# Moving 52 of 416 attribute gathers ahead of the second graph pass, and halving a staging ring, in a four-layer GNN kernel

### Which function is being tuned?

```python
# L1: per edge, el from src and er and x from dst, summed over src
e = el[src] + er[dst]
e = jnp.exp(jax.nn.leaky_relu(e, negative_slope=0.2))
rowsum = jax.ops.segment_sum(e, src, num_segments=N)
w = e / jnp.maximum(rowsum, EPS)[src]
heads = [jax.ops.segment_sum(w[:, hd:hd + 1] * x[dst], src, num_segments=N) for hd in range(H)]
...
# L2, twice
m = jax.ops.segment_sum(xt[src], dst, num_segments=n) * Binv[:, None]
out = jax.ops.segment_sum(m[dst], src, num_segments=n) * Dinv[:, None]
...
# L3
src = node_in[edge_src]
s0 = src[:, :MUL]
s1 = src[:, MUL:].reshape(-1, MUL, 3)
a0 = edge_attr[:, 0:1]
a1 = edge_attr[:, 1:4]
...
messages = msg_ang * msg_rad
agg = jax.ops.segment_sum(messages, edge_dst, num_segments=node_in.shape[0])
...
x = _layernorm(x + _L0_gnn_ref(x, edge_index, ...), axis=-1)
x = _layernorm(x + _L1_gnn_ref(x, ...), axis=-1)
x = _layernorm(x + _L2_gnn_ref(x, edge_index, ...), axis=-1)
x = _layernorm(x + _L3_gnn_ref(x, edge_attr_4, edge_attr_10, ...), axis=-1)
```

### What was edited?

Three things. GpSimd issues the attribute gathers of the first 52 columns (EARLY) as soon as the layers are done, ahead of the X1T gathers, and the other 364 where all 416 were. The ring of turned blocks, AMT, has 4 places where it had 8, and lies behind COUNTS where it lay in the free space of the large buffer. Its stores signal semaphores of their own (am_out, one per place), and the v rows kept for the second half of a layer have theirs (v_kept); before, both shared one set.

```diff
--- before.py
+++ after.py
@@ -44,7 +44,7 @@
 FIRST = 16512
 HOT = 12
 LAG = 9
-AMRING = 8
+EARLY = 52
 
 
 class Signal:
@@ -321,8 +321,7 @@
     assert o_S + W * 512 + 512 <= o_h and o_left + RIGHT * 640 + 400 + 1280 <= o_sm
 
     COUNTS = view(o_S, 4, 896)
-    AMT = view(o_big + 256, AMRING, 4, 128)
-    assert 256 + AMRING * 512 <= o_ring - o_big
+    AMT = view(o_S + 3584, 4, 4, 128)
     RS1 = ACC[:, :, 256:260]
     TA = view(o_S, 2, 5, 256)
     b1_1 = view(o_sm + 256, 64)
@@ -464,12 +463,7 @@
     fetched = [Landed(nc, f"fetched{k}") for k in range(4)]
     tables_out = [Landed(nc, f"tables_out{k}") for k in range(2)]
     ordered = [Landed(nc, f"ordered{k}") for k in range(KS)]
-    kept = [Landed(nc, f"kept{k}") for k in range(AMRING)]
-
-    def am_kept(f):
-        k = f % AMRING
-        return kept[k]((2 * len(range(k, G, 5)) if k < 5 else 0) + f // AMRING + 1)
-
+    v_kept = [Landed(nc, f"v_kept{k}") for k in range(5)]
 
     group_in = [Landed(nc, f"group_in{k}") for k in range(VRING)]
     GROUP_IN = {name: n * (G // VRING) for n, name in enumerate(("k0", "v0", "k1", "v1", "l1"))}
@@ -481,6 +475,7 @@
     table_clear = Landed(nc, "table_clear")
     counted = [Landed(nc, f"counted{k}") for k in range(4)]
     left_in = [Landed(nc, f"left_in{k}") for k in range(RIGHT)]
+    am_out = [Landed(nc, f"am_out{k}") for k in range(4)]
     y_out = [Landed(nc, f"y_out{k}") for k in range(4)]
     fin = Landed(nc, "fin")
 
@@ -650,12 +645,12 @@
                 load_places(i)
             for i in range(G):
                 SY.wait_ge(*gathered(f"k{l}", i))
-                SY.dma_start(VE[i], KV[:, i % 5, :, 256:512]).then_inc(kept[i % 5].sem, 16)
+                SY.dma_start(VE[i], KV[:, i % 5, :, 256:512]).then_inc(v_kept[i % 5].sem, 16)
                 if i + 6 < G:
                     load_places(i + 6)
             SY.wait_ge(*scored(f"k{l}", G))
             for k in range(5):
-                SY.wait_ge(*kept[k]((l + 1) * len(range(k, G, 5))))
+                SY.wait_ge(*v_kept[k]((l + 1) * len(range(k, G, 5))))
             def load_emb(n):
                 if n >= 2:
                     SY.wait_ge(*hidden_mm("v1", 6 * n - 6))
@@ -774,7 +769,7 @@
                     u, first, nb = blocks(f)
                     SY.wait_ge(*block_copied("l1", f + 1))
                     SY.dma_start(AM[128 * first:128 * (first + nb), 128 * u:128 * (u + 1)].rearrange("(b p) s -> p b s", p=128),
-                                 AMT[:, f % AMRING, 0:nb, :]).then_inc(kept[f % AMRING].sem, 16)
+                                 AMT[:, f % 4, 0:nb, :]).then_inc(am_out[f % 4].sem, 16)
             if n + 6 < G:
                 load_sources(n + 6)
 
@@ -783,8 +778,8 @@
         n = 0
         for h, name in enumerate(HOPS):
             if h == 1:
-                for f in range(8 * W - AMRING, 8 * W):
-                    SY.wait_ge(*am_kept(f))
+                for k in range(4):
+                    SY.wait_ge(*am_out[k](2 * W))
             for part in range(5):
                 for u in range(W):
                     if n >= RIGHT:
@@ -944,7 +939,7 @@
             for i in range(G):
                 if i >= 5:
                     GP.wait_ge(*scored(k_, i - 4))
-                    GP.wait_ge(*kept[i % 5](l * len(range(i % 5, G, 5)) + i // 5))
+                    GP.wait_ge(*v_kept[i % 5](l * len(range(i % 5, G, 5)) + i // 5))
                 gather(k_, i, KVT, 512, isrc, o_big)
             if l == 0:
                 GP.wait_ge(*zeros_out(4))
@@ -972,6 +967,15 @@
                                 in_=ones[:, 0:1], in_offset=None, bounds_check=TABLE - 1,
                                 compute_op=ALU.add).then_inc(counted[k].sem, 16)
 
+        def add_attributes(cols):
+            for c in cols:
+                GP.indirect_dma_start(
+                    out=PA[:, c, 2:6], out_offset=None, in_=ATTR,
+                    in_offset=bass.IndirectOffsetOnAxis(ap=PA[:, c, 0:1].bitcast(I), axis=0), bounds_check=R1 - 1,
+                    compute_op=ALU.add).then_inc(attr_back.sem, 16)
+
+        GP.wait_ge(*attr_out(1))
+        add_attributes(range(EARLY))
         GP.wait_ge(*index_made("l1", 1))
         GP.wait_ge(*acc_clear("l1", 1))
         for w in range(4):
@@ -981,12 +985,7 @@
                 GP.wait_ge(*weighed("l1", i - 5))
             gather("l1", i, X1T, 72, idst, o_ring)
 
-        GP.wait_ge(*attr_out(1))
-        for c in range(T):
-            GP.indirect_dma_start(
-                out=PA[:, c, 2:6], out_offset=None, in_=ATTR,
-                in_offset=bass.IndirectOffsetOnAxis(ap=PA[:, c, 0:1].bitcast(I), axis=0), bounds_check=R1 - 1,
-                compute_op=ALU.add).then_inc(attr_back.sem, 16)
+        add_attributes(range(EARLY, T))
         GP.wait_ge(*acc_clear("l3", 1))
         for k in range(4):
             GP.wait_ge(*y_out[k](len(range(k, W, 4))))
@@ -1790,8 +1789,8 @@
             d.then(V.scalar_tensor_tensor(H[:, w0:w1_], t, -1.0, H[:, w0:w1_], ALU.add, ALU.add))
             yield from norm_windows("a0", part)
 
-        for f in range(8 * W - AMRING, 8 * W):
-            V.wait_ge(*am_kept(f))
+        for k in range(4):
+            V.wait_ge(*am_out[k](2 * W))
         V.wait_ge(*w_landed(W_LOADS["l2"]))
         V.tensor_scalar(W1c[0:64, 64:128], W1c[0:64, 64:128], float(1.0 / np.sqrt(3.0)), None,
                         ALU.mult).then_inc(w11_scaled.sem, 1)
@@ -2080,7 +2079,7 @@
                     S.activation(SC[:, 4 * i + k, 8:16], bank[(4 * i + k) % 8][:, 256:264],
                                  ACT.Identity, bias=FL[:, 4 * i + k:4 * i + k + 1]).then_inc(self_edge.sem, 1)
             for k in range(5):
-                S.wait_ge(*kept[k]((l + 1) * len(range(k, G, 5))))
+                S.wait_ge(*v_kept[k]((l + 1) * len(range(k, G, 5))))
             copy_scan(f"w{l}", SPs)
 
             S.activation(view(o_acc, W * 280), iota[:, 0:1].to_broadcast([128, W * 280]), ACT.Copy).then_inc(sums_clear.sem, 1)
@@ -2204,9 +2203,9 @@
         def copy_blocks(f):
             _, _, nb = blocks(f)
             S.wait_ge(*block_turned("l1", f + 1))
-            if f >= AMRING:
-                S.wait_ge(*am_kept(f - AMRING))
-            S.activation(AMT[:, f % AMRING, 0:nb, :], bank[f % 2][:, 0:128 * nb].rearrange("p (b s) -> p b s", s=128),
+            if f >= 4:
+                S.wait_ge(*am_out[f % 4](f // 4))
+            S.activation(AMT[:, f % 4, 0:nb, :], bank[f % 2][:, 0:128 * nb].rearrange("p (b s) -> p b s", s=128),
                          ACT.Copy).then_inc(block_copied.sem, 1)
 
         for it in range(G + 4):
```

### What did one profiled run look like?

The page is one execution under the profiler, slowest core; times in us unless marked ns, Lnnn a source line. Parts: engine busy times, 40 slices in busy tenths (PEclk is TensorE's granted clock), DMA queues, the critical chain, the costliest instruction groups (busy, mean ns, idle before and its releaser), DMA issues.

```text
span 5215.0 us, 60302 instructions
## 1 busy us (share of the span) xinstructions
PE 3586.2 (69%) x15291; PEld 2658.2 (51%) x15291; DVE 2877.1 (55%) x6726; ACT 1861.9 (36%) x5462; POOL 3689.3 (71%) x3085
## 2 busy tenths in 40 slices
PE   4555444466897444439979946666589999788886
PEld 3333323344575223225646634444368887577776
DVE  6465656888543445467875336667652224344445
ACT  1143433566333333337753311111120100256565
POOL 4466666888888666678888875666787887866664
PEclk9876766899898666669989968877799999889898
DMA  7688888565324888867653246566559899656565
GB/s 261 194 282 282 281 276 243 127 161 130 55 24 105 281 281 285 281 161 182 168 137 31 14 100 167 171 168 174 101 141 272 239 266 254 163 171 176 173 176 138
DMA packets 734946, 951.06 MB, mean 182 GB/s; under 512 B 277381, under 2 KB 526260, under 8 KB 734472
## 3 DMA queue, kind: packets, MB, share of 16 engines
q1 hardware_dynamic: 419634, 538.30, 33.0%
q0 software_dynamic: 298192, 385.84, 31.5%
q10 hardware_dynamic: 16774, 23.00, 1.2%
HBM read 727.03 MB, written 219.80 MB: 182 GB/s over the span
## 4 chain that ended last, share of the span: by engine, by line
issue 26%; PE 23%; POOL 21%; DVE 14%; another core or an unknown queue 6%; DMA 5%; SPq 3%; DVEq 1%; ACT 1%; POOLq 0%; ACTq 0%
PE bank L2658 10%; POOL ATT L970 7%; POOL arena L933 7%; POOL sc L956 7%; PE bank L2783 6%; PE bank L2780 4%; DVE arena L1474 2%; DVE arena L1384 2%; DMA sc<-arena 2%; SPq L626 2%; DMA ATT<-arena 2%; DVE arena L1754 2%; DVE arena L1360 1%; SPq L622 1%
## 5 line engine op out<-in xcount | busy, mean ns | idle before, releaser
L933 POOL DMA_INDIRECT arena<-KVT,arena x832 | 806.0, 969 | 479.3 <-issue 278.5
L2498 PE MATMUL bank<-arena 128*128 128x264 f32 x1664 | 604.6, 516 | 672.6 <-issue 389.1
L2498 PEld LDWEIGHTS bank<-arena 128*128 128x128 f32 x1664 | 388.8, 251 | 887.4 <-issue 609.1
L986 POOL DMA_INDIRECT arena<-ATTR,arena x416 | 663.8, 1596 | 155.8 <-issue 155.8
L970 POOL DMA_INDIRECT ATT<-arena x391 | 643.2, 1645 | 127.1 <-issue 112.6
L956 POOL DMA_INDIRECT sc<-arena x391 | 641.8, 1641 | 127.3 <-issue 112.2
L1474 DVE TENSOR_TENSOR arena<-arena,bank 128x256 f32<-128x256 f32 x832 | 297.6, 412 | 575.5 <-remote 431.9
L933 POOL DMA_INDIRECT arena<-X1T,arena x416 | 413.1, 993 | 253.2 <-issue 132.3
L933 POOL DMA_INDIRECT arena<-YT,arena x416 | 403.5, 970 | 221.2 <-issue 105.0
L2455 PE MATMUL bank<-arena 128*128 128x273 f32 x1664 | 457.9, 413 | 141.4 <-DVE arena L1533 92.3
L2271 ACT ACTIVATE arena<-arena 128x128 f32<-128x128 f32 x1248 | 375.3, 387 | 272.5 <-DVE arena L1360 149.8
(11 more groups left out here) (334 smaller groups left out, 6424.4 us busy)
## 6 DMA issues: line engine op xcount, KB each, us to landing
VE<-arena SPq DMA_DIRECT2D x208, 512.0 KB
arena<-VE SPq DMA_DIRECT2D x208, 512.0 KB
left<-ATT SPq DMA_DIRECT2D x250, 320.0 KB
left<-AM SPq DMA_DIRECT2D x250, 320.0 KB
ATT<-arena POOLq DMA_DIRECT2D x25, 1600.0 KB, 6.3
arena<-LOCT SPq DMA_DIRECT2D x312, 128.0 KB
arena<-ATT SPq DMA_DIRECT2D x75, 384.0 KB
AM<-arena SPq DMA_DIRECT2D x100, 256.0 KB
```

The costliest lines, as they stand in the source:

```text
L933: GP.indirect_dma_start(out=ring[:, i % n, k, :], out_offset=None, in_=table, in_offset=bass.IndirectOffsetOnAxis(ap=idx[:, 4 * i + k:4 * ...
L986: GP.indirect_dma_start(out=PA[:, c, 2:6], out_offset=None, in_=ATTR, in_offset=bass.IndirectOffsetOnAxis(ap=PA[:, c, 0:1].bitcast(I), axi ...
L2498: mm = P.matmul(b_[:, 0:264], OHQ[:, i % 3, k * 128:(k + 1) * 128], QS[:, i % 4, k, :], start=True, stop=True)
```

### How long did it take before?

| | |
|---|---|
| time, median of 3 | 5212.85 us (5205.46 to 5216.13) |
| profiled execution, its time | 5216.13 us |
| its span | 5215.0 us |
| mean granted TensorE clock | 0.837 |
| busy: PE, DVE, ACT, POOL | 3586.2, 2877.1, 1861.9, 3689.3 us |
| L970 counting scatters x391 | 643.2 us busy |
| L933 gathers of X1T x416 | 413.1 us busy |
| L986 attribute gathers x416 | 663.8 us busy |

### Did it help?

Slower: a run takes 1.4% more time than it did.

The changed kernel takes 5294.03 us (median of 4 runs, 5285.0 to 5301.71) against 5214.49 us (4 runs, 5205.46 to 5224.77): a ratio of 1.0144, 95% interval 1.0129 to 1.016, slower by 67 to 83 us. The medians of four stand 80 us apart. Over all 13 executions of the changed kernel (5281.95 to 5301.71 us) the median is 5289.21 us and the distance 75 us, as by the ratio. The profiled execution after has a span of 5280.8 us, 65.8 us over the one before. Two stretches that the change does not touch were shorter in it: the one ahead of the change's place by 5 us (the last counting scatter starts at 3048.91 instead of 3053.89), and the last pass by 4.6 us.

A forecast was written before the change was run, and what follows sets the result against it. The prediction took GpSimd's instruction stream to bound the kernel where the change acts. It summed 5213 + 102 - 5 - 9 + 9 = 5310 us, range 5275 to 5360, with slower at 0.93.

The forecast's parts named there:

- 52 gathers cost 102 us: On GpSimd's stream ahead of the l1 pass: the 52 moved attribute gathers, at 1.97 us each, add 102 us.
- the pass cannot win it back: In the l1 pass, 6.4 us per group against GpSimd's 5.0: VectorE holds the ring back, so a late start shifts the pass.
- The rival: In the l1 pass: GpSimd catches up at 5.0 us per group, absorbing the shift; 5204 us; faster was given 0.05.
- 5 us come back at the opening: At the l1 pass's start: first count blocks are turned during the delay, until TensorE's order stops at the fourth group; 5 us back.
- 9 us come back in front of the YT gathers: After the last YT store: with 52 fewer attribute gathers behind the pass, GpSimd is free before the tables land; 9 us back.
- the ring of 4 adds 9 us: In the l1 pass: turned blocks fall from 8 to 4 stages, 12.8 us of cover; 9 us added, an estimate.

### Why was the prediction right, and where its terms were off?

The kernel was forecast at 5310 us, slower by 97 us. It took 5294 us, slower by 75 us by the ratio.

**What makes it slower.** GpSimd issues all indirect transfers of the kernel in one stream. After the last counting scatter every other engine soon waits for what this stream does next, the first X1T gathers. The change puts 52 attribute gathers between the two. They took 96.4 us in the trace, and in the 91 us of these that were looked at VectorE was never busy. With these early gathers alone and the ring left as it was the kernel was 1.0151 times as long (+78 us), with the ring alone 1.0002 times (+1 us). With 104 early gathers instead of 52 it grew by another 96 us, the full 1.85 us per gather. This is the main cause, and it is shown.

The Trainium skill, "DMA: Bandwidth & Descriptors", section "SWDGE vs HWDGE vs iDMA", says that a transfer that accumulates has to be issued by GpSimd. By that rule the attribute gathers, which add, could not be handed to SyncE's queue; no run here tried it, and in the traces they stand on GpSimd alone.

**The step "52 gathers cost 102 us" was a little high.** I took 1.97 us each from the 416 during the hops. Ahead of the pass, beside few other transfers (25 GB/s in the stretch), they took 1.854 us, so 96.4 us.

**The step "the pass cannot win it back" held.** The rival was that GpSimd, with its own 5.0 us per group against the pass's 6.4, would catch up. GpSimd was not what set the pace: it waited 121.0 us for VectorE to free its ring before and 119.3 us after, and from the first window sum to the last the pass took 664.9 and then 670.8 us. On another chip the kernel that only changes the ring took 640.2 us for it, the one that only moves the gathers 661.6 us: the pass lost time rather than winning any.

**The step "5 us come back at the opening" was the largest miss.** 19 us did: from the first X1T gather to the first window sum the pass took 47.1 us before and 28.1 after. In the kernel before the first X1T gathers start together with the first loads and stores of the count blocks, at 3057 to 3077 us. In the changed kernel the first five blocks were turned and three of them copied by 3062 us, long before the gathers at 3147 us. TensorE stopped at the third group, not at the fourth as I had written, because its logit products for the third wait for the first group's logits. The refund does not grow with the number of early gathers: 15 of 22 us, 18 of 96 and 18 of 193 came back, the end's share included. Why the opening was slow stays open. With the ring alone changed it took 46.7 us. With fills between the gathers and none moved, the gathers and the loads start together too, and the same stretch took 28.0 us, which speaks against starting together as the cause; but that kernel ran on a chip from which no trace shows the slow opening.

**The step "9 us come back in front of the YT gathers" held, its size in part by luck.** From the first hop product to the first YT gather it is 746.9 us before and 738.6 after, 8.3 us, as GpSimd was through with the attributes 82 us before the tables had landed. The 9 us had been read off the one trace of the kernel before. From the kernel that only changes the ring to the one that only moves the gathers, on one chip, this stretch fell by 24.0 us, while the pass grew by 21.4 us: with nothing moved ahead, the kernel with the shorter pass (640.2 us against 664.9) is the one in which this stretch was longer (762.3 us against 746.9), as YT waited longer for the attributes. The two together, 2.6 us won, are as near to nothing as from the kernel before to the changed one (8.3 - 5.9 = 2.4 us).

**The step "the ring of 4 adds 9 us" was wrong.** It had been read off ScalarE's "remote" wait of 174.5 us, as if that were a wait for places in the ring. With the ring alone changed the kernel moved by -4 to +7 us. The wait was 174.5 and 243.1 us in two kernels with 8 places and 216.1 and 238.7 us in two with 4. "Remote" names no cause, and no run shows that the number of places is one, or that the wait costs the kernel time.

Summed anew: 96.4 - 19.0 + 5.9 + 0.3 - 8.3 = 75.3 us, which is the measured 75 (67 to 83). The forecast was 22 us too high: 6 us in the cost of the gathers, 14 at the opening and 9 for the ring, less the 5.9 us that the pass grew and that had no term, and 1 us of rest. What lengthened the pass is not settled.

**What I expected of a variant was wrong.** I held that the same gathers would be free inside the pass, where GpSimd waits. Spread over it, one behind every second group, they cost 35 us. With fills of the same length in their stead, without transfers, the kernel was 29 us faster. So the cost of gathers inside the pass is not GpSimd's issue time. Whether it is their transfers, their place in the queue among the X1T gathers, or both, stays open, and so does why holding the X1T gathers back shortens the pass (629.8 us from the first to the last of them, against 664.3 with twelve early gathers on the same chip). ScalarE's "remote" wait does not settle it: it was 74 us in the held pass and 283 with the spread gathers (710.8 us), but 174.5 us in the pass of 665.0 us before and more, 243.1 and 238.7 us, in shorter ones of 648.5 and 651.4 us.

### What carries over to other kernels?

Before work is moved to the front of an engine's stream, look at what the next instruction there releases: if all other engines are idle until it lands, each moved instruction costs its full time, and the gain at the far end is no more than the gap there (12 us in the trace of the kernel before, 27 in that with only the ring changed). A stretch read from one trace can be off by that much, so compare traces from the same chip. An engine's waiting time inside a pipelined pass is not free room for more transfers; try it, and try the same hold without transfers beside it to tell the two apart. Do not charge a wait called "remote" to the ring that stands next to it before a run with that ring changed has shown it.

### What did the runs show of the hardware that was not expected?

- GpSimd spends 1.55 us on an indirect gather that adds (median of 416) and 0.95 us on a plain one, with 0.30 us between instructions: 1.85 and 1.25 us a piece, 128 rows each. The adding one moves 4 floats a row, the plain one of X1T 72.
- Slowing the issue of gathers sped up a pass: with 52 fills of 1.82 us put among 416 gathers the kernel took 0.9944 times as long (0.993 to 0.9957). The gathers kept their 0.95 us of issue. GpSimd's wait for its ring, 121.2 us in another kernel on that chip, was gone, and ScalarE's "remote" wait was 74.0 us against 195.0.
- In the same kernel VectorE's one-hots (128x512, bf16) took 358 ns in the mean, against 448 ns with twelve early gathers on that chip; its products and window sums were as long as before. Why is open.
- Halving the ring of turned blocks, from four groups of cover to two, had no effect beyond the noise (1.0002, 0.9992 to 1.0013), though its copies wait some 240 us in the pass.
